# The closing chain of a fused decoder layer: quantisation order, down projection and Gelu table

**Trace summary.** The page is one execution under the profiler, slowest core; times in us unless marked ns, Lnnn a source line. Parts: engine busy times, 40 slices in busy tenths (PEclk is TensorE's granted clock), DMA queues, the critical chain, the costliest instruction groups (busy, mean ns, idle before and its releaser), DMA issues.

```text
span 277.0 us, 7528 instructions; the slowest of 8 cores (273.1 to 277.0 us)
## 1 busy us (share of the span) xinstructions
PE 225.8 (82%) x3182; PEld 194.4 (70%) x3182; DVE 151.1 (55%) x291; ACT 155.6 (56%) x303; POOL 90.3 (33%) x103
## 2 busy tenths in 40 slices
PE   0699548998989899769999997999999999835343
PEld 0599424978878776559989885988888888723231
DVE  2001950288987333422547388355758755655844
ACT  2036604455884750567768774676858658672160
POOL 0015100157997440573144366316361300000000
PEclk9999957999999999999999998999999999995575
DMA  6998960600020020560230212134000000000000
GB/s 129 259 265 183 282 157 0 190 3 0 2 75 2 0 74 2 168 194 8 72 123 34 76 37 115 32 124 156 2 0 2 2 5 2 5 2 0 1 17 17
DMA packets 18259, 19.52 MB, mean 70 GB/s; under 512 B 7986, under 2 KB 16818, under 8 KB 18226
## 3 DMA queue, kind: packets, MB, share of 16 engines
q1 hardware_dynamic: 18226, 19.04, 24.3%
HBM read 18.81 MB, written 0.23 MB: 69 GB/s over the span
## 4 chain that ended last, share of the span: by engine, by line
PE 38%; DVE 11%; issue 3%; ACT 3%; POOL 2%; DVEq 0%; POOLq 0%; ACTq 0%
PE banks L1246 9%; PE banks L150 9%; PE banks L159 8%; PE banks L1263 6%; PE banks L1284 2%; DVE xa_PB L1511 2%; ACT xa_PB L1398 2%; DVE xa_RD L1531 2%; PE banks L1313 1%; POOL all_CW L134 1%; DVE xa_RAW L1620 1%; PE banks L1327 1%; POOL xa_CF L1200 1%; DVE xa_RAW L1623 1%; DVE xa_CR L1534 1%
## 5 line engine op out<-in xcount | busy, mean ns | idle before, releaser
L1398 ACT ACTIVATE xa_PB<-banks,xa_BIA,xa_SCL 125x896 f32<-125x896 f32 x48 | 50.1, 1095 | 15.1 <-PE banks L1246 14.8
L1511 DVE TENSOR_SCALAR xa_PB<-xa_PB 125x1792 f32<-125x1792 f32 x24 | 28.4, 1183 | 39.7 <-ACT xa_PB L1398 39.7
L134 POOL TENSOR_TENSOR all_CW<-all_CTX,all_CH 128x500 fp32r<-128x500 f32 x24 | 32.0, 1335 | 54.8 <-ACT all_CH L129 54.5
L159 PE MATMUL banks<-all_WVlow,all_CH 128*125 128x256 f32 x96 | 27.5, 286 | 0.0
L159 PE MATMUL banks<-all_WVhigh,all_CH 128*125 128x256 f32 x96 | 27.5, 286 | 0.0
L159 PE MATMUL banks<-all_WVhigh,all_CW 128*125 128x256 f32 x96 | 27.3, 285 | 0.0
L150 PE MATMUL banks<-all_CH,all_WKhigh 128*128 128x500 f32 x48 | 22.2, 463 | 2.2 <-DVE all_KXlow L182 2.2
L1246 PE MATMUL banks<-xa_QShigh,all_KXhigh 64*125 64x224 f32 x144 | 21.5, 295 | 2.6 <-POOL xa_QSlow L1173 1.9
L150 PE MATMUL banks<-all_CH,all_WKlow 128*128 128x500 f32 x48 | 19.6, 408 | 0.0
L1246 PE MATMUL banks<-xa_QShigh,all_KXlow 64*125 64x224 f32 x144 | 19.6, 269 | 0.0
L1246 PE MATMUL banks<-xa_QSlow,all_KXhigh 64*125 64x224 f32 x144 | 19.6, 268 | 0.0
(11 more groups left out here) (221 smaller groups left out, 578.2 us busy)
## 6 DMA issues: line engine op xcount, KB each, us to landing
all_CTX<-in_ctxT SPq DMA_DIRECT2D x12, 500.0 KB, 3.7
fw_QUT<-in_W_quT SPq DMA_DIRECT2D x4, 512.0 KB, 10.2
fw_QUT<-in_W_o SPq DMA_DIRECT2D x4, 512.0 KB, 9.7
xa_RAW<-in_w_gating SPq DMA_DIRECT2D x4, 512.0 KB, 4.5
xa_RAW<-in_w_linear SPq DMA_DIRECT2D x2, 512.0 KB, 4.9
fw_lent<-in_ku SPq DMA_DIRECT2D x1, 520.0 KB, 5.1
fw_lent<-in_W_qr SPq DMA_DIRECT2D x2, 256.0 KB, 8.6
fw_lent<-in_W_qr SPq DMA_DIRECT2D x4, 128.0 KB, 4.2
```

Of the source, the lines that this page charges most:

```text
L134: nc.gpsimd.tensor_tensor(self.CW[:, j % 2, kt, :], self.CTX[:, j % 2, kt, :], self.CH[:, j % 2, kt, :], ALU.subtract).then_inc(self.low, 1)
L159: mm = nc.tensor.matmul(v_bank[0:TK, i * H:(i + 1) * H], parts[a][:, j % 2, kt, tokens], self.WV[c][:, kt, :], start=(kt == 0 and a == c), ...
L1398: nc.scalar.activation(PB[:, n % PB_RING, i, :, :], banks[0:TK, 2 * i:2 * i + KT, 0:QW], ACT.Exp, scale=SCL[:, at:at + 1], bias=BIA[:, at: ...
L1511: nc.vector.tensor_scalar(e, e, E_HI, E_LO, ALU.min, ALU.max).then_inc(clipped, 1)
```

**Old kernel.**

- median of 3 runs: 278.39 us
- the profiled execution's own time: 278.81 us
- its span, slowest core (all cores): 277.0 us (273.1 to 277.0)
- TensorE busy in the span: 225.8 us (82%)
- VectorE busy: 151.1 us (55%)
- ScalarE busy: 155.6 us (56%)
- GpSimd busy: 90.3 us (33%)
- TensorE's granted clock, 250 to 266 us: 0.50
- the same, 267 to 268 us: 1.00
- the same, 270 to 277 us: 0.50

**Computes.**

```python
x = x + attn(layernorm(x), ...)                      # causal latent attention, 56 tokens
x = x + xattn(layernorm(x), ctx, mask, ...)          # cross-attention over 1500 tokens, 16 heads of 16
x = x + ffn(layernorm(x), w_gating, w_linear)        # 256 -> 1024 -> 256

def xattn_end(ctx):                                  # what closes the cross-attention
    delta = rs * (ctx @ Wo.T + bo)
    return (delta - mean(delta)) / sqrt(var(delta) + 1e-5) * ln_gamma + ln_beta

def ffn(x, w_gating, w_linear):                      # _qdot: both sides to fp8 e4m3, result bf16
    gate_value = gelu(_qdot(x, w_gating[0]))
    activations = gate_value * _qdot(x, w_gating[1])
    return _qdot(activations, w_linear)
```

**Change tried.** On VectorE the first pair's two products move ahead of the last sequence's normalisation, its two tops and the first remainder ahead of the second pair's layernorm, and the second remainder behind the second pair's quantisation. On TensorE the first pair's down projection moves from ahead of the second pair's transpose to behind its gate and up blocks. `D8` becomes a buffer of its own with room for all four halves, and `Y` holds both pairs. The first pair's copy out of PSUM moves to ScalarE, at the end of its list, and its residual sum to GpSimd. ScalarE loads the table with Gelu right after the second pair's last deviation.

```diff
--- before.py
+++ after.py
@@ -1082,13 +1082,14 @@
         spent = context.CTX[:, :, :, :].rearrange("p i k n -> p (i k n)").bitcast(BF16)
         G, GV, UP, PR_ = (spent[:, i * 2 * FW:(i + 1) * 2 * FW].rearrange("p (a n) -> p a n", a=2) for i in range(4))
         spent = RAW[:, :, :].rearrange("p i n -> p (i n)")
-        C8, D8 = (spent[:, i * FW:(i + 1) * FW].bitcast(BF16).rearrange("p (a n) -> p a n", a=2) for i in range(2))
+        C8 = spent[:, 0:FW].bitcast(BF16).rearrange("p (a n) -> p a n", a=2)
+        D8 = sb("D8", [P, 2 * PAIRS, FW], BF16)
         H8, T8 = (spent[:, 2 * FW + i * FW // 2:2 * FW + (i + 1) * FW // 2].bitcast(FP8).rearrange("p (a n) -> p a n", a=2) for i in range(2))
-        Y = sb("Y", [T, H], BF16)
+        Y = sb("Y", [T, PAIRS, H], BF16)
         id_ready, ff_turned, xb_ready, gate_done, up_done, gate_ready, up_ready, gv_ready, prod_ready, half_ready = (
             sem(s) for s in ("id_ready", "ff_turned", "xb_ready", "gate_done", "up_done", "gate_ready", "up_ready", "gv_ready", "prod_ready", "half_ready"))
-        t_ready, clamped, rest_ready, merged, y_done, y_ready, r_ready, stored = (
-            sem(s) for s in ("t_ready", "clamped", "rest_ready", "merged", "y_done", "y_ready", "r_ready", "stored"))
+        t_ready, clamped, rest_ready, merged, y_done, y_ready, r_ready, last_y_ready, last_r_ready, stored = (
+            sem(s) for s in ("t_ready", "clamped", "rest_ready", "merged", "y_done", "y_ready", "r_ready", "last_y_ready", "last_r_ready", "stored"))
 
         FF_BANKS = (((V_BANK, K_BANK), (V_BANK, K_BANK)), ((0, 2), (1, 3)))
         Y_BANKS = (V_BANK, K_BANK)
@@ -1156,7 +1157,7 @@
                     if j in PIECE_AFTER:
                         load_piece(PIECE_AFTER[j])
                 for g in range(PAIRS):
-                    sp.wait_ge(r_ready, g + 1)
+                    sp.wait_ge((r_ready, last_r_ready)[g], 1)
                     sp.dma_start(out[g * T:(g + 1) * T, :], X[:, g, :]).then_inc(stored, 16)
                 sp.wait_ge(stored, 16 * PAIRS)
 
@@ -1207,6 +1208,8 @@
                         spread_queries(2)
                     if n == 2 * STEPS + 1:
                         spread_queries(3)
+                pool.wait_ge(y_ready, 1)
+                nc.gpsimd.tensor_tensor(X[:, 0, :], X[:, 0, :], Y[:, 0, :], ALU.add).then_inc(r_ready, 1)
 
             @block.tensor
             def _(pe):
@@ -1324,7 +1327,7 @@
                     for m in range(FT):
                         if m % (FT // 2) == 0:
                             pe.wait_ge(merged, 2 * g + m // (FT // 2) + 1)
-                        mm = nc.tensor.matmul(bank[Y_BANKS[g]][0:T, 0:H], ff_tile(D8, m), WL8[:, m * H:(m + 1) * H],
+                        mm = nc.tensor.matmul(bank[Y_BANKS[g]][0:T, 0:H], ff_tile(D8[:, 2 * g:2 * g + 2, :], m), WL8[:, m * H:(m + 1) * H],
                                               start=(m == 0), stop=(m == FT - 1))
                     mm.then_inc(y_done, 1)
 
@@ -1354,10 +1357,10 @@
                 values_product(ALL - 1)
                 spread_sums(B - 1)
                 project_delta(1)
-                output(0)
                 turn_quantized(1)
                 gate_and_up(2)
                 gate_and_up(3)
+                output(0)
                 output(1)
 
             @block.scalar
@@ -1428,6 +1431,10 @@
 
                         act.wait_ge(w_top, ALL_PIECES)
                     nc.scalar.activation(H8[:, e % 2, :], PR_[:, e % 2, :], ACT.Copy, scale=0.5, saturate=False).then_inc(half_ready, 1)
+
+                def keep_first_output():
+                    act.wait_ge(y_done, 1)
+                    nc.scalar.activation(Y[:, 0, :], bank[Y_BANKS[0]][0:T, 0:H], ACT.Copy).then_inc(y_ready, 1)
 
                 keep_rows(0)
                 context.keep(nc, act, EARLY_UNITS - 2, bank[K_BANK], bank[V_BANK])
@@ -1465,6 +1472,7 @@
                 half_product(1)
                 delta_scale(1, 0)
                 delta_scale(1, 1)
+                nc.scalar.preload_act_table_set("gelu_apprx_tanh_and_others")
                 keep_quantized(1)
                 for e in (2, 3):
                     keep_gate(e)
@@ -1472,6 +1480,7 @@
                     gelu(e)
                 for e in (2, 3):
                     half_product(e)
+                keep_first_output()
 
             @block.vector
             def _(dve):
@@ -1615,21 +1624,17 @@
                     dve.wait_ge(half_ready, e + 1)
                     nc.vector.tensor_scalar(C8[:, e % 2, :], H8[:, e % 2, :], FP8_MAX / 2, -FP8_MAX / 2, ALU.min, ALU.max).then_inc(clamped, 1)
                     dve.wait_ge(clamped, e + 1)
-                    if e >= 2:
-                        dve.wait_ge(y_done, 1)
-                    nc.vector.tensor_tensor(D8[:, e % 2, :], H8[:, e % 2, :], C8[:, e % 2, :], ALU.subtract).then_inc(rest_ready, 1)
+                    nc.vector.tensor_tensor(D8[:, e, :], H8[:, e % 2, :], C8[:, e % 2, :], ALU.subtract).then_inc(rest_ready, 1)
                     dve.wait_ge(rest_ready, e + 1)
                     dve.wait_ge(t_ready, e + 1)
-                    nc.vector.scalar_tensor_tensor(out=D8[:, e % 2, :], in0=D8[:, e % 2, :], scalar=2.0, in1=T8[:, e % 2, :],
+                    nc.vector.scalar_tensor_tensor(out=D8[:, e, :], in0=D8[:, e, :], scalar=2.0, in1=T8[:, e % 2, :],
                                                    op0=ALU.mult, op1=ALU.add).then_inc(merged, 1)
 
-                def add_output(g):
-                    dve.wait_ge(y_done, g + 1)
-                    if g:
-                        dve.wait_ge(r_ready, g)
-                    nc.vector.tensor_copy(Y[:, :], bank[Y_BANKS[g]][0:T, 0:H]).then_inc(y_ready, 1)
-                    dve.wait_ge(y_ready, g + 1)
-                    nc.vector.tensor_tensor(X[:, g, :], X[:, g, :], Y[:, :], ALU.add).then_inc(r_ready, 1)
+                def add_last_output():
+                    dve.wait_ge(y_done, 2)
+                    nc.vector.tensor_copy(Y[:, 1, :], bank[Y_BANKS[1]][0:T, 0:H]).then_inc(last_y_ready, 1)
+                    dve.wait_ge(last_y_ready, 1)
+                    nc.vector.tensor_tensor(X[:, 1, :], X[:, 1, :], Y[:, 1, :], ALU.add).then_inc(last_r_ready, 1)
 
                 normal_rows(0)
                 normal_rows(1)
@@ -1667,21 +1672,20 @@
                     if n in (3 * STEPS + 2, 3 * STEPS + 4):
                         keep_up((n - 3 * STEPS - 2) // 2)
                 read_output(B - 1)
+                for e in range(2):
+                    product(e)
                 for step in range(4):
                     normalize_output(B - 1, step)
                 for e in range(2):
-                    product(e)
+                    product_top(e)
+                product_rest(0)
                 for step in (READ, STATS, AGGR, EPSV, CENTER):
                     delta(1, step)
-                for e in range(2):
-                    product_top(e)
                 for step in (JOIN, STATS3, AGGR3, EPS3):
                     delta(1, step)
-                for e in range(2):
-                    product_rest(e)
                 for step in (QUANT, WIDEN):
                     delta(1, step)
-                add_output(0)
+                product_rest(1)
                 for e in (2, 3):
                     keep_up(e)
                 for e in (2, 3):
@@ -1689,7 +1693,7 @@
                     product_top(e)
                 for e in (2, 3):
                     product_rest(e)
-                add_output(1)
+                add_last_output()
 
 
 def tables():
```

**Predicted.** The prediction took VectorE's last dependent chain, ending with the last output stored, to bound the kernel. Earlier quantisation (3.0 us) plus the hidden table load (1.06 us) made 4.1 us, giving 274.2 us, 80% range 273.0 to 275.8.

**After the run.** Change in run time: -1.4%.

| | before | after |
|---|---|---|
| runs | 277.4 and 278.39 us | 273.61, 273.91 and 274.04 us |
| the profiled execution's own time | 278.81 us | 273.61 us |
| its span, slowest core (all cores) | 277.0 us (273.1 to 277.0) | 271.8 us (268.0 to 271.8) |
| TensorE, VectorE, ScalarE, GpSimd busy | 225.8, 151.1, 155.6, 90.3 us | 224.3, 150.7, 155.6, 90.8 us |

The middle one of the three times after is 273.91 us, and the ratio after to before is 0.9855, with a 95% interval of 0.9809 to 0.99: the kernel is faster by 1.5%, or 4.0 us, with 2.8 to 5.3 us inside the interval. The change is clear of the noise and smaller than 2%.

What follows compares the result with a forecast made beforehand.

Steps and rivals of the forecast that it cites:

- it saves nothing more: TensorE ahead of the second pair's transpose: the first pair's down projection was over when the quantised rows came; no gain.
- GpSimd's added residual sum: End of the kernel: with the first store it lies beside the last VectorE work and should end before it.
- The two terms taken in full: The two savings: earlier quantisation and everything behind, given as 3.0 us, and the table load in idle time, 1.06 us.
- The second pair's quantisation 3.0 us earlier: VectorE's closing chain: 3.0 us saved for quantisation, transpose, gate block and everything behind.
- 2.69 us of waiting: Deviation there at 258.43, quantisation only at 261.12, behind the first pair's clamp, remainder and merge; it starts 2.69 us earlier.
- 0.4 for the tops that leave the layernorm: Second pair's normalisation on VectorE: with both tops gone, quantisation starts about 0.4 us earlier still.
- 0.1 for the products: VectorE: the two products now ahead of the softmax normalisation cost about 0.1 us.
- the tops and one remainder fit under the projection: VectorE during the last output projection: 0.69 + 1.6 = 2.3 us of work fits within its 3.75 us.
- The table load was to save 1.06 us: ScalarE: the 1.28 us load at 266.01 moves into idle time; at most 1.1 us less a 0.04 gap counts.
- the gap assumed behind that copy: Between the second up copy's end and the second pair's product: about 0.04 us, taken off the load's 1.1 us.
- The possible 0.5 us from a higher TensorE clock: Last down projection: ending nearer the gate block and first pair's product, the clock may run higher, up to 0.5 us less.
- The strongest way to slower: VectorE stalls on late inputs, GpSimd's sum stretches VectorE, table load delays the quantised copy: over 4.1 us, giving 279.5 us.

**Where the prediction held, and which of its steps failed.**

Times below are counted from the copy of the last sequence's attention output out of PSUM, and the closing stretch runs from there to the copy of the last feed-forward output out of PSUM: 27.90 us before (245.99 to 273.89 in the profile of before), 23.77 us after (244.88 to 268.65).

The forecast time was close, but two of the steps under it failed. The first pair's down projection, moved behind the gate and up blocks, was put at nothing ("it saves nothing more"). It gave 0.26 us by itself, and without it most of the gain from the new order on VectorE is lost: with this move alone undone the stretch grew by 2.52 us. GpSimd's added residual sum was put at nothing too. It lengthened a VectorE instruction on the final chain, and so the chain, by 0.35 us. These errors and two smaller ones nearly cancelled, so that the total came out as close as it did is in part luck.

The main cause of the gain is VectorE's new order, together with the down projection's late place, which lets it reach the gate block. The second pair's quantisation no longer waits for the first pair's two tops and its clamp, remainder and merge steps (the merge is the remainder times 2 plus the top), and starts 3.05 us earlier (12.08 us behind the copy of the last attention output instead of 15.13). With VectorE's old order put back alone, the quantisation returned to 15.13 us, the closing stretch grew from 23.77 to 26.80 us, and the ratio to the kernel before was 0.9946 instead of 0.9855. The gate block's input was copied 3.31 us earlier with both moves (13.28 instead of 16.59 us), and only 0.78 us earlier with the down projection ahead of the transpose (15.81).

The measured parts:

| part | us | from |
|---|---|---|
| VectorE's order | -3.03 | old order put back: 26.80 against 23.77 |
| down projection behind the gate and up blocks | -0.27 | that same run against the kernel before: gate input at 16.32 against 16.59 |
| Gelu table early | -1.18 | load put back: 24.95 against 23.77 |
| GpSimd's sum beside VectorE | +0.35 | one merge 0.97 us instead of 0.62; sum left out: 23.41 |
| sum | -4.13 | 23.77 against 27.90 |

The first two rows belong together. How they split depends on which move is undone: undoing the down projection's move alone cost 2.52 us, which would leave 0.78 for VectorE's order. Undoing each of two parts thus does not give two independent prices.

Point by point:

- The total of 4.1 us and 274.2 us was close: 4.13 us in the stretch, 4.0 us by the ratio, 273.91 us measured, inside the stated range. The gain is below 2%, as forecast, and clear of the measurement's uncertainty. The two terms taken in full, 2.99 and 1.06, make 4.05 us. What was missed in one direction (0.06 in the quantisation, 0.26 in the down projection, 0.12 in the table load) and in the other (0.35 from GpSimd's sum) leaves 0.09, so 4.14 against the 4.13 measured. The forecast time of 274.2 us lies a little below its own sum, as 278.39 less 4.05 is 274.3. The times alone could not have tested these terms, as their interval spans 2.5 us; the rows do.
- The second pair's quantisation 3.0 us earlier (2.69 us of waiting, 0.4 for the tops that leave the layernorm, less 0.1 for the products): right at 3.05, with small shifts in it. Of the 2.69 us 2.58 were saved, since VectorE starts the quantisation 0.11 us behind the recorded end of the deviation also where nothing stands ahead of it (256.96 against 256.65 + 0.20). Removing the tops from the second layernorm gave 0.47 us, not about 0.4: the join into X starts 10.62 us behind the first row before (256.61 - 245.99) and 10.15 after. The two products ahead of the normalisation were to cost 0.1 us and cost nothing: they run from 245.19 to 245.87, while TensorE spreads the sums, and the normalisation starts 1.13 us behind the copy on both cores. That the tops and one remainder fit under the projection was right, with 1.62 us of VectorE idle left ahead of its result.
- The first pair's down projection leaves TensorE's path ahead of the transpose, but "it was over when the quantised rows came; it saves nothing more": this is a step that failed. Before, the quantised rows were ready at 261.85 us (261.56 + 0.29), but TensorE was busy with the down projection until 262.35 (261.25 + 1.10), and ScalarE's copy of the transposed rows began at 262.58:

```profile
261.25 1.10 PE L1327 MATMUL banks<-xa_WL,xa_RAW 128*112 128x256 bf16 x4 [0.46 <-DVE xa_RAW L1623]
261.56 0.29 DVE L1583 CAST xa_XQ<-xa_X 112x256 bf16<-112x256 fp8e4 x1
...
262.58 0.36 ACT L1406 ACTIVATE xa_XB<-banks 128x224 bf16<-128x224 bf16 x1 [4.15 <-PE banks L1291]
```

  After, the copy follows the ready rows by 0.47 us (258.16 - 257.69) instead of 0.73, which is 0.26 us less. And the place matters far more in the new order: with the down projection alone put back ahead of the transpose, TensorE waited for the second merge and the stretch grew by 2.52 us, to 26.29. The two moves are one change; neither should be judged by itself.
- The table load was to save 1.06 us, and saved 1.18. The mechanism was as said: the load hid in ScalarE's idle time, and VectorE's second up copy took over as what sets the product. The 0.12 us more lie in the gap assumed behind that copy: the product's recorded start (262.32) lies 0.09 us ahead of the copy's recorded end (261.78 + 0.63), where 0.04 us behind it had been assumed. The Trainium skill, ScalarE: Activation LUTs, section "What ACT_TABLE_LOAD costs", gives about 1283 ns for the load and about 1380 ns more for a drain, 2.66 us per switch. The trace agrees with the first number (1.28 us); a drain of that length did not show here. In the kernel before, the load ended at 267.29 us (266.01 + 1.28) and the Gelu started at 267.30, and with the load put back into the changed kernel the Gelu again started 0.01 us behind it (263.53 against 262.24 + 1.28).
- GpSimd's sum and the first store were to lie beside VectorE's last work and end before it. The sum did end before it, but this is the second step that failed, since lying beside it had a cost: it stretched a merge on the path from 0.62 to 0.97 us, and without the sum the merge took 0.62 again. That is the term that was left out, 0.35 us. The forecast had named such a stretch only as part of the way to slower. The merge reads two tensors in SBUF, as GpSimd's sum does. The Trainium skill, SBUF — State Buffer, section "Who interferes with whom", says that a VectorE instruction with two SBUF inputs and a GpSimd instruction that reads SBUF take turns on a shared read interface, and that the second to come waits. The trace agrees in kind: the remainder step, already running at 264.20, kept its 0.63 us, and the merge, at 264.86, came after GpSimd had started (264.39) and was the one that grew. By a full wait for the sum's recorded end it would have grown by 265.35 - 264.86 = 0.49 us; it grew by 0.35. That the two share an interface is what that section states; the runs show only that the merge is longer with the sum beside it.
- The possible 0.5 us from a higher TensorE clock did not come. The granted clock was 1.00 from 262 to 265 us, and the first pair's down projection ran as it rose (0.79 in the stretch from 261.5 to 262), its eight matmuls in 1.12 us, but that one is not on the path. In the stretch from 265.5 to 266 us the clock was 0.50 again, and the last down projection's two halves of four matmuls took 1.07 and 1.10 us as before.
- The strongest way to slower had three parts: products and remainder that stall VectorE on late inputs, a GpSimd sum that stretches VectorE's steps, and a table load that delays the copy of the quantised rows. Only the second came, and far smaller than the 4.1 us and more that it would have taken. The hoisted products and the remainder stalled nowhere. Of the table load's possible delay nothing is seen either, although its margin is gone: it ends at 258.15 us and ScalarE's next copy starts at 258.16, and with the load taken out of that place the copy started no earlier (13.29 us against 13.28).

The windows of the changed kernel show the clock (columns: stretch, its length, then busy time and count for TensorE, its weight loads, VectorE, ScalarE and GpSimd; then the granted clock, DMA share and GB/s).

```profile
258.00:261.00 3.00, 2.55 (x29) 2.43 (x28) 1.88 (x4) 1.05 (x3) 0.00 (x0) 0.50 0.00 0
262.00:265.00 3.00, 0.66 (x7) 0.41 (x4) 2.86 (x8) 1.93 (x5) 0.61 (x1) 1.00 0.00 0
266.00:269.00 3.00, 2.15 (x8) 1.32 (x8) 1.74 (x4) 0.00 (x0) 0.00 (x0) 0.50 0.13 38
```

**What to carry to other kernels.**

On an engine that works its list in order, look at the row on the final chain that starts later than its input is there, and ask what stands between: here 2.69 us lay between a deviation ready at 258.43 us and a quantisation at 261.12, and moving the work between, which nobody needed yet, gave most of the gain once its consumer on TensorE was moved as well. When a producer is moved back, move its consumer back on its own engine too, or that engine stands at the consumer (2.52 us here). Work that is handed to GpSimd for the last microseconds is not free while VectorE's path reads two SBUF tensors; in this chain it cost 0.35 us of the 4.48 (3.03 + 0.27 + 1.18) that the other parts gave.

**What the runs showed of the hardware that was not expected.**

- A GpSimd sum of 112x256 f32, 0.96 us long, lengthened one VectorE scalar_tensor_tensor of 128x448 bf16 beside it from 0.62 to 0.97 us on every core of the changed kernel; the instruction that was already running did not grow. With the sum left out the merge took 0.62 us.
- Two matmuls of 128x224 f32 right behind the last values product took 0.65 us where the granted clock was still 1.00 and 1.11 us where it had fallen to 0.50. Which of the two a core met made 0.46 us of its closing stretch, in both kernels.
- After 3.17 us of gate and up matmuls at a granted clock of 0.50, the clock rose to 1.00 as that block ended, both before (0.84 in the stretch from 266 to 267 us, 1.00 in the next) and after (0.79 in the stretch from 261.5 to 262 us, 1.00 in the next). It was 0.50 again before the last down projection in both, although that now comes 4.2 us behind the block's end (265.98 - 261.75) instead of 5.1 (271.22 - 266.16), and another 1.12 us of matmuls ran between.
